# Layer 1's second group of keys and first values projected in the prologue, with three small moves

### What does this kernel compute?

```python
# x, ctx: (32, 128, 256); 16 heads of 16; 8 experts, 2 chosen per token
x = x + tanh(g_xattn[0]) * L0_xattn(layernorm(x), ctx, ctx, W_Q, b_Q, W_K, b_K, W_V, b_V, W_O, b_O)
x = x + tanh(g_ffn[0])   * L0_moe(layernorm(x), router_w, router_b, W1, b1, W2, b2)   # relu, width 1024
x = x + tanh(g_xattn[1]) * L1_xattn(layernorm(x), ctx, ctx, mask, Wq, Wk, Wv)         # key mask and causal
x = x + tanh(g_ffn[1])   * L1_moe(layernorm(x), router_w, w_gate, w_up, w_down)       # silu(gate) * up, width 512

# attention of layer 1
scores = (q @ Wq)(k @ Wk)^T / 4 - (1 - v_mask) * 1e9 - causal * 1e9, per head
out = softmax(scores) @ (v @ Wv)
```

### Which lines change?

- In the prologue of layer 1 the context of group 1 is split, and its two key projections and the first of its two value projections are made; they leave the steps in which they stood. The low part of that context is made by GpSimd between its two memsets of KXR.
- The meaningless matmuls that TensorE makes in that prologue (WARM1) go from 28 to 14.
- The turn of the rows of the experts' tile 0 goes from step 125 to step 126, in both layers.
- VectorE's copy of the ranks (vrk) of the last two groups goes from step at + 25 to at + 24, in both layers.
- The last low part of the down weights of the last tile of layer 1 is made by VectorE, not GpSimd.

```diff
-WARM, WARM1 = 8, 28
+WARM, WARM1 = 8, 14
-LIST0, W0, TX, LIST1 = 116, 124, (125, 126), 172
+LIST0, W0, TX, LIST1 = 116, 124, (126, 126), 172
...
-            self.rk, self.exp, self.gates2, self.vrk, self.rank, self.rows = at + 24, at + 24, at + 25, at + 25, at + 26, at + 27
+            self.rk, self.exp, self.gates2, self.vrk, self.rank, self.rows = at + 24, at + 24, at + 25, at + 24, at + 26, at + 27
...
+def done_first(L, name, g, n):
+    return (L, g) == (1, 1) and (name == "k" or (name, n) == ("v", 0))
...
-            return v_w3 if n == 3 and L == 1 and i < KE else (p_w0, v_w1, v_w2, p_w3)[n]
+            return v_w3 if n == 3 and L == 1 and (i < KE or i == NT - 1) else (p_w0, v_w1, v_w2, p_w3)[n]
...
+        for n in range(2):
+            place[1, "k", 1, n] = (BK, BO_)[n]
+        place[1, "v", 1, 0] = SB_[0]
...
# pe_first, layer 1, behind the WARM1 matmuls
+                for m in range(2):
+                    w.wait_ge(*v_k[1, 0, m])
+                    pe_key(e, w, 1, 1, m)
+                w.wait_ge(*a_v[1, 0, 0])
+                pe_value(e, w, 1, 1, 0)
             for t in range(2):
                 pe_turn(e, w, L, 0, t)
             for m in range(2):
-                w.wait_ge(*v_k[L, 0, m])
+                w.wait_ge(*v_k[L, L, m])
                 pe_query(e, w, L, 0, m)
...
# pe_step, ahead of the scores
+                if (L, i) == (1, 0):
+                    w.wait_ge(*a_v[1, 1, 0])
...
# act_first
             if L == 1:
+                act_context(e, w, 1, 1)
                 keys(e, w, 1, 0)
+                for m in range(2):
+                    act_key(e, w, 1, 1, m)
+                act_value(e, w, 1, 1, 0)
...
# dve_first, behind dve_norm of group 0
+            if L == 1:
+                for m in range(2):
+                    dve_key(e, w, 1, 1, m)
...
# dve_experts, end of each tile
+            if L == 1:
+                low_w(e, w, 1, NT - 1, 3)
...
# pool_first, between the two memsets
+            if L == 1:
+                pool_context(e, w, 1, 1)
             e.memset(KXF[:, 1], 0.0).then_inc(*s_kz(L, 1))
...
# pool_experts, end
-            low_w(e, w, L, NT - 1, 3)
+            if L == 0:
+                low_w(e, w, 0, NT - 1, 3)
```

More of the change, by code:

```diff
@@ L362, in program @@
         v_w1, v_w2, p_w0 = (mark(n, tiles) for n in ("v_w1", "v_w2", "p_w0"))
-        p_w3 = mark("p_w3", [k for k in tiles if k[0] == 0 or k[1] >= KE])
-        v_w3 = mark("v_w3", [(1, i) for i in range(KE)])
+        p_w3 = mark("p_w3", [k for k in tiles if k[0] == 0 or KE <= k[1] < NT - 1])
+        v_w3 = mark("v_w3", [(1, i) for i in range(KE)] + [(1, NT - 1)])
         def l_w(L, i, n):
-            return v_w3 if n == 3 and L == 1 and i < KE else (p_w0, v_w1, v_w2, p_w3)[n]
+            return v_w3 if n == 3 and L == 1 and (i < KE or i == NT - 1) else (p_w0, v_w1, v_w2, p_w3)[n]
         v_c, p_c = chain("v_c"), chain("p_c")
@@ L406, in uses_step @@
                     for n in range(2):
-                        if (g := grp(s, at[n])) is not None:
+                        if (g := grp(s, at[n])) is not None and not done_first(L, name, g, n):
                             out.append(((name, g, n), empty[L, g, n]))
@@ L464, in experts_out @@
             w.wait_ge(*v_h[L, NT - 1, 3])
-            w.wait_ge(*p_w3[L, NT - 1])
+            w.wait_ge(*l_w(L, NT - 1, 3)[L, NT - 1])
             w.wait_ge(*d_fy[(NT - 1) % 2][L, NT - 1, 1])
@@ L815, in act_step @@
                 e.activation(PT[:, i % 3].rearrange("p h k -> p (h k)"), pt_place["p", i][:, :], ACT.Copy).then_inc(*a_pt(L, i))
-            if (g := grp(s, -2)) is not None:
+            if (g := grp(s, -2)) is not None and (L, g) != (1, 1):
                 act_context(e, w, L, g)
-            for at, take in ((X0, act_turn), (Q0, act_query), (K0, act_key), (V0, act_value)):
+            for name, at, take in (("xt", X0, act_turn), ("q", Q0, act_query), ("k", K0, act_key), ("v", V0, act_value)):
                 for n in range(2):
-                    if (g := grp(s, at[n])) is not None:
+                    if (g := grp(s, at[n])) is not None and not done_first(L, name, g, n):
                         take(e, w, L, g, n)
@@ L1021, in dve_rests @@
         def dve_rests(e, w, L, s):
-            for at, rest in ((X0, dve_turn), (Q0, dve_query), (K0, dve_key)):
+            for name, at, rest in (("xt", X0, dve_turn), ("q", Q0, dve_query), ("k", K0, dve_key)):
                 for n in range(2):
-                    if (g := grp(s, at[n])) is not None:
+                    if (g := grp(s, at[n])) is not None and not done_first(L, name, g, n):
                         rest(e, w, L, g, n)
```

### Where does the old version spend its time?

The page is one execution under the profiler, slowest core; times in us unless marked ns, Lnnn a source line. Parts: engine busy times, 40 slices in busy tenths (PEclk is TensorE's granted clock), DMA queues, the critical chain, the costliest instruction groups (busy, mean ns, idle before and its releaser), DMA issues. The chain is left out here.

```text
span 1638.2 us, 37322 instructions
## 1 busy us (share of the span) xinstructions
PE 1542.0 (94%) x12728; PEld 1397.3 (85%) x12728; DVE 1210.2 (74%) x2795; ACT 1231.5 (75%) x2854; POOL 823.1 (50%) x890
## 2 busy tenths in 40 slices
PE   6999999989999999999998999999998998899996
PEld 5788887878999999999986777777777898899996
DVE  5677777767899598777766788888876877666663
ACT  4888888877887688888863877777786775677774
POOL 3124444435676666565553113333323676577776
PEclk9999999999999999999999999999999999999999
DMA  3223333246677988887743334333226788888883
GB/s 113 53 53 79 78 76 76 53 127 188 192 237 223 262 247 257 252 228 226 236 133 82 73 83 111 106 102 104 73 77 194 195 222 229 233 231 221 232 224 86
DMA packets 208989, 256.56 MB, mean 157 GB/s; under 512 B 29555, under 2 KB 156788, under 8 KB 208800
## 3 DMA queue, kind: packets, MB, share of 16 engines
q1 hardware_dynamic: 187040, 219.53, 47.4%
q0 software_dynamic: 21120, 34.39, 8.1%
q10 hardware_dynamic: 640, 0.26, 0.1%
HBM read 194.53 MB, written 45.74 MB: 147 GB/s over the span
## 5 line engine op out<-in xcount | busy, mean ns | idle before, releaser
L1418 POOL TENSOR_TENSOR KXR<-U,KXR 128x1024 fp32r<-128x1024 f32 (+1 forms) x139 | 332.1, 2389 | 220.3 <-ACT KXR L870 219.6
L473 PE MATMUL ps<-QR,KXR 128*128 128x256 f32 x1248 | 364.1, 292 | 18.6 <-POOL KXR L1418 7.0
L474 PE MATMUL ps<-QR,KXR 128*128 128x256 f32 x1248 | 355.7, 285 | 0.0
L475 PE MATMUL ps<-QR,KXR 128*128 128x256 f32 x1248 | 355.7, 285 | 0.0
L870 ACT ACTIVATE KXR<-U 128x1024 fp32r<-128x1024 f32 (+1 forms) x312 | 289.0, 948 | 84.9 <-DMA U<-in_wpack 46.7
L808 ACT ACTIVATE U<-ps,mx 128x128 f32<-128x128 f32 x1024 | 298.4, 405 | 17.6 <-DVE mx L1238 17.3
L473 PEld LDWEIGHTS ps<-QR,KXR 128*128 128x128 f32 x1248 | 241.8, 194 | 23.0 <-issue 12.0
L474 PEld LDWEIGHTS ps<-QR,KXR 128*128 128x128 f32 x1248 | 241.8, 194 | 0.0
L475 PEld LDWEIGHTS ps<-QR,KXR 128*128 128x128 f32 x1248 | 241.6, 194 | 0.0
L1238 DVE TENSOR_REDUCE mx<-ps 128x4 f32<-128x512 f32 x256 | 174.3, 683 | 66.6 <-PE ps L475 35.4
L1418 DVE TENSOR_TENSOR KXR<-U,KXR 128x1024 fp32r<-128x1024 f32 (+1 forms) x173 | 197.2, 1170 | 26.4 <-ACT KXR L870 26.1
(11 more groups left out here) (228 smaller groups left out, 3967.1 us busy)
## 6 DMA issues: line engine op xcount, KB each, us to landing
U<-in_wpack SPq DMA_DIRECT2D x234, 512.0 KB, 4.8
U<-in_wpack SPq DMA_DIRECT2D x78, 256.0 KB, 4.4
KXR<-U SPq DMA_DIRECT2D x504, 32.0 KB
U<-xs_scr SPq DMA_DIRECT2D x39, 258.0 KB, 4.4
U<-xs_scr SPq DMA_DIRECT2D x39, 257.0 KB, 4.3
U<-in_ctx_t SPq DMA_DIRECT2D x16, 512.0 KB, 5.2
U<-ys_scr SPq DMA_DIRECT2D x32, 256.0 KB, 3.2
U<-in_L_ffn_b SPq DMA_DIRECT2D x39, 128.0 KB, 3.6
```

Source lines behind the costliest of these rows:

```text
L473: e.matmul(o, wh, xh, start=first, stop=False)
L474: e.matmul(o, wh, xl, start=False, stop=False)
L475: return e.matmul(o, wl, xh, start=False, stop=done)
L1418: e.tensor_tensor(w_cols(L, WL, n), w_raw(L, n), hi, ALU.subtract).then_inc(*l_w(L, i, n)(L, i))
```

### What were the times without the change?

| quantity | value |
|---|---|
| median of three runs | 1638.02 us (1637.99 to 1639.85) |
| profiled execution: its own time | 1640.02 us |
| its span in the trace | 1638.2 us |
| TensorE matmul busy | 1542.0 us (94%) |
| VectorE busy | 1210.2 us (74%) |
| ScalarE busy | 1231.5 us (75%) |
| GpSimd busy | 823.1 us (50%) |
| idle before TensorE's L551, by VectorE's L1248 | 10.6 us in 7 waits |
| idle before TensorE's L488, by VectorE's L1180 | 9.0 us in 12 waits |

### What was predicted before the run?

TensorE was taken to bound the kernel almost everywhere. The terms 3.3 + 1.2 - 1 + 1.5 + 1.3 + 1 gave 7.3 us, so 1630.7 us, range 1627.5 to 1635.5.

### Faster or slower?

About level: a run takes 0.33% less time than it did.

| | before | after |
|---|---|---|
| median, 20 runs each, taken together | 1638.18 us (1634.33 to 1640.24) | 1632.26 us (1629.6 to 1635.83) |
| ratio | | 0.9967, 95% interval 0.996 to 0.9975 |
| profiled execution: its time, its span | 1640.02, 1638.2 us | 1632.05, 1630.2 us |
| GpSimd's split and VectorE's longest addition in the prologue | none, 0.48 us | 2.37 us, 2.15 us |

The account below looks back on a forecast made before the run.

Parts of the forecast that it names:

- Projections out of full steps: Layer 1: keys and half the values move into prologue room between the layers; up to 4.2 us leave full steps, 3.3 counted.
- GpSimd's split beside the additions of rows: Layer 1's prologue: the split runs beside VectorE's additions; one took 1.47 us where others take 0.48, so 1 us lost.
- TensorE's pace ahead of the queries: Late prologue: TensorE idles less, slow matmuls return to full pace; 1.6 us come back, 1.2 counted.
- The turn of tile 0's rows: Turning a step later lets TensorE do step 126 within waits of 8.6 us; about 1 us per layer, 1.5 counted.
- Ranks: Earlier copy of the ranks removes at most the 2.8 us wait; 1.3 us counted.
- The end: Kernel's end: GpSimd's 1.27 us operation stands ahead of the last scatters; 1 us comes off.

### Why was the prediction right in its range, and wrong in four terms?

The forecast was 1630.7 us, 7.3 us faster. Measured were 1632.26 us and 5.4 us by the ratio (4.1 to 6.5): inside the range, faster as forecast, three quarters of the size. The main cause of the outcome is that 3.7 us left the full steps of layer 1, of which the prologue took 1.9 back, and that the small moves gave some 2 to 3 us more. With the prologue part alone (group 1's context split and its keys and first values made ahead, 14 meaningless matmuls fewer) the kernel was 2.9 us faster (1.0 to 5.1), with the three small moves alone (turn of tile 0's rows, copy of the ranks, last low part) 2.6 us (1.1 to 4.2).

Of the six terms one was a little too pessimistic and five too hopeful. With what the traces show of them, and 1.3 us for the turn by its time, they make some 4 us, below the forecast 7.3 and at the lower end of what was measured. The range was wide enough to hold that.

- **Projections out of full steps, 3.3 us: right, in part by luck.** In every trace in which the keys and values moved, the steps up to layer 1's unit 16 were 3.7 to 3.8 us shorter, and 0.0 with the small moves or the turn alone. But with the split alone moved they were 1.0 us shorter, since in before an addition of 1.47 us was held there by the split and now takes 0.48. So the projections themselves gave 2.7 to 2.8 us, and the forecast had no term for the addition that is set free. The moved projections cost the prologue no time of TensorE: they ran from 870.19 us to before the turns, where TensorE had made meaningless matmuls or been idle.
- **GpSimd's split beside the additions of rows, 1 us: right in mechanism, mis-sized.** The addition that meets the split took 2.15 us, not 0.45, and the norm came 1.9 us later behind the first addition (10.74 against 8.81 us). With the split alone moved, and nothing else, the addition took 1.94 us and the norm was 1.7 us late. With the split made by VectorE none was long, and the norm was 1.1 us late, which is that split's own 1.19 us. I had taken the 1.47 us of one row for the price; but such an addition ends with the other engine's operation, so the price is what is left of it, nearly all of the 2.4 us here. Another 0.2 us is a small operation of 0.40 us that ends together with GpSimd's memset (873.13 + 0.40 and 869.99 + 3.53), where it took 0.17 us before. The Trainium skill says the same of both operations: in "SBUF — State Buffer", section "Who interferes with whom", an instruction of VectorE with two inputs in SBUF contends with one of GpSimd that reads SBUF, not with one that only writes, and one of VectorE in a two-port mode contends with GpSimd. The traces agree with the first: additions beside memsets took 0.45 to 0.49 us, the one beside the split 2.15. That the small operation was in a two-port mode no trace here shows. Set against the 1.0 us that comes back in the steps, the split's move costs 0.9 us in all, close to the forecast 1. That is luck: the forecast had the loss too small by 0.9 us and left out the 1.0 that comes back.
- **TensorE's pace ahead of the queries, 1.2 us: wrong.** The step that failed reads: "TensorE idles less ahead of the queries", so that full pace comes back. In sum it did idle a little less (2.59 and 1.67 us, against 3.12 and 1.50), and still the products behind it were slow: seven of twelve in after, eight before, six to eleven in the six other kernels, eleven of them also where all 28 meaningless matmuls stayed. The windows below show a granted clock of 0.50, the lower of the two levels, 1.2 GHz. In this one pair of traces 0.7 us did come back between the norm and the first extremes (12.11 us before, 11.38 after), for the most part because the turns were still at full clock in after (1.09 us) and no longer in before (1.82 us). But it doesn't repeat: with the same prologue, in the kernel with the prologue part alone and in the whole change without the move of the turn, that stretch took 12.30 and 12.29 us.
- **The turn of tile 0's rows, 1.5 us: right in direction, its place and size uncertain.** The wait for the rows fell from 8.6 to 1.8 us; a new one of 4.9 us, for ScalarE's part of step 126, stands in its place. Among executions whose first 28 us were equally long the first tiles of layer 0 came 1.9 to 2.0 us earlier with the turn moved. In layer 1 the same stretch differed from before by -1.6 to +0.4 us with it and by 0.0 to +1.1 without it. In the time it is 1.3 us with the turn alone (0.8 slower to 3.4 faster). Where the rest went is not shown: the tiles that wait for weights do not take it back regularly.
- **Ranks, 1.3 us: right in direction, too much.** The 2.8 us wait fell to 0.6. In layer 1 tiles 5 to 8 took 2.1 to 3.0 us less with the earlier copy (0 to 1.1 less without it), but tiles 8 to 11 lost 1.9 again, in after in waits for low weights of 1.56 and 2.22 us; layer 0 keeps 0.6 us. So by the traces about 0.6 us is left. The copy was not varied alone.
- **The end, 1 us: wrong in size.** It was 0.3 us. I had set the price of GpSimd's 1.27 us operation against it. But the evictions that the scatter needs ended at 1623.20, only 0.78 us ahead of it (1623.98), and without the operation it still followed 0.50 us behind them. Only the difference of the two was to be had. This is read from traces alone, but from all: from the turn of layer 1's last tile to the end it took 0.3 us less in the four kernels with this move, and as long as before, to 0.01 us, in the three without.

The windows of before, then of after, over TensorE's first keys in the prologue, the turns behind the norm and the products behind those (busy time, granted clock, share of DMA, GB/s):

```profile
861.00:862.60 1.60, 1.60 (x8) 1.00 0.19 64
876.00:877.90 1.90, 1.82 (x8) 0.57 0.97 284
879.50:882.50 3.00, 3.00 (x7) 0.50 0.11 38
```

```profile
859.40:862.60 3.20, 3.20 (x9) 0.50 0.25 67
877.10:878.30 1.20, 1.09 (x8) 1.00 0.29 50
880.00:882.80 2.80, 2.80 (x7) 0.50 0.73 249
```

The first keys of the prologue, at 861 us of before at full clock (1.00), ran at 0.50 in after. Nothing ahead of them was changed in that kernel but the turn and the ranks. From the first product to the first addition it took 6.44 us, where it took 5.09 before, and these 1.4 us are part of the prologue's +2.6 us: 1.4 here and 1.9 to the norm, less the 0.7 behind it. With the turn alone, and the prologue as before, it took 6.45 us too, so it is not the moved work that costs them.

### What carries over to other kernels?

Work moved into an idle stretch has to be priced on every engine it touches: TensorE's matmuls were free, and the split that fed them lengthened the chain on VectorE by 1.9 us, half of what the steps gave. And work that leaves a place gives back there what it cost its neighbours (1.0 us of the 3.7), which belongs in the sum too. Where an addition of VectorE with two inputs starts beside such an operation of GpSimd, reckon with the whole remaining length of that operation, or make it on VectorE (1.19 us against 1.9). And one profiled pair is not a result: 8.0 us between two spans were 5.4 us by twenty runs each, and only stretches that repeat over several kernels' traces tell a term of the sum.

### What did the runs show of the hardware?

- An addition of VectorE that starts while GpSimd makes an elementwise operation (the split of a group's context, 2.4 us) ends 0.28 us behind that one's end: 870.33 and 870.05 in after, 866.02 and 865.74 with the split alone, 892.37 and 892.09 in the steps of before. By itself it takes 0.45 to 0.49 us, and beside memsets no longer. One that had begun 0.26 us before the split wasn't held: it took 0.48 us (863.00, with the split alone).
- TensorE's granted clock stood at 1.00 in the turns behind a gap of 2.59 us and at 0.50 behind the next gap, of 1.67 us, in after; in before it had fallen already in the turns (0.57) behind a gap of 3.12 us. The length of the gap does not order them: the eight turns took 1.97 us behind gaps of 2.44 us (split on VectorE) and 4.90 us (split alone), and 1.09 us behind gaps of 2.87 us (turn alone) and 3.16 us (small moves). At the first keys, behind a gap of 2.50 us in both traces, it was 1.00 in before and 0.50 in after. It was also low there in the kernels with the prologue part and in that with the turn alone, and not in those with the three small moves or with the split alone. The kernel with the prologue part alone has the code of before up to there, so the same code came out both ways; by what it is decided stays open.
- The time before the first extremes of layer 0 was 28.6 us in three executions and 2.3 to 2.5 us less in five, on kernels with the same code up to there. The 20 runs of before spread over 5.9 us.
